# Mixer input weights: the load of a pair's first unit issued two pairs ahead, from the middle of a pair's queue order

## The diff under test

The load of B's weights for the next pair moves to the head of the step. The load of A's weights for the next pair is no longer issued there: each step instead loads A for the pair after the next, behind the `CSE` loads and `WO` of A, as soon as GpSimd has made `WL` of A for the next pair. `WO` of A moves from behind the differences to ahead of this load, and so ahead of them. The A weights of pair 1 are issued before the loop. The last steps are peeled by one more, since the wrap of the unit number needs a constant. No engine other than SyncE has different instructions, apart from that peeling.

```diff
--- before.py
+++ after.py
@@ -1006,13 +1006,15 @@
         def turns(eng, step, close):
 
             step(Turn(eng, 0), 0, None)
-            with eng.Fori(0, PAIR - 2) as k:
+            with eng.Fori(0, PAIR - 3) as k:
                 step(Turn(eng, k + 1), 0, 0)
+            step(Turn(eng, PAIR - 2), 0, 0)
             step(Turn(eng, PAIR - 1), 0, 0)
             step(Turn(eng, PAIR), 1, 0)
             step(Turn(eng, PAIR + 1), 1, 1, opening=True)
-            with eng.Fori(0, PAIR - 3) as k:
+            with eng.Fori(0, PAIR - 4) as k:
                 step(Turn(eng, k + (PAIR + 2)), 1, 1)
+            step(Turn(eng, LAST - 1), 1, 1)
             step(Turn(eng, LAST), 1, 1, more=False)
             step(Turn(eng, LAST + 1), None, 1, more=False)
             close(1)
@@ -1058,18 +1060,20 @@
             sp.wait_ge(sem("csm_stored"), 16 * 8)
             sp.wait_ge(sem("csd_stored"), 16)
             load_differences(0, 0)
+            sp.wait_ge(sem("m_wl"), 1 + CREDIT)
+            load_zx(0, 2)
 
             def step(t, front, back, more=True, opening=False):
                 if front is None:
                     return
                 b = front
 
-                def next_zx(par):
-                    sp.wait_ge(sem("m_wl"), t.at(par))
+                def next_zx(u, ahead):
+                    sp.wait_ge(sem("m_wl"), t.at(u))
                     if isinstance(t.g, int):
-                        load_zx(par, (2 * t.g + 2 + par) % UNITS)
+                        load_zx(u % 2, (2 * (t.g + ahead) + u % 2) % UNITS)
                     else:
-                        load_zx(par, t.tile(b, 2 + par))
+                        load_zx(u % 2, t.tile(b, 2 * ahead + u % 2))
 
                 def load_cse(par):
                     sp.wait_ge(sem("m_e"), t.at(par - 2))
@@ -1082,18 +1086,19 @@
                                  a["w_out"][ds(t.tile(b, par), 1), :, :].squeeze(0)).then_inc(sem(f"wo_loaded{par}"), 16)
 
                 if more:
-                    next_zx(0)
+                    next_zx(B, 1)
                 load_cse(0)
                 load_cse(1)
+                load_wo(0)
+                if more and not (isinstance(t.g, int) and t.g + 2 > LAST):
+                    next_zx(A + 2, 2)
                 if more:
-                    next_zx(1)
                     sp.wait_ge(sem("m_d"), t.head(B, 1))
                     if isinstance(t.g, int):
                         after = t.g + 1
                         load_differences(after // PAIR, 2 * (after % PAIR))
                     else:
                         load_differences(b, t.tile(b, 2))
-                load_wo(0)
                 load_wo(1)
 
             turns(sp, step, lambda b: None)
```

## The computation

```python
zxbcdt = hidden_states @ W_in                 # (2, 512, 256) @ (256, 8512)
z, xbc, dt = ...                              # 4096, 4352 and 64 columns
xbc = _causal_conv1d(xbc, conv_w, conv_b)     # 4 taps, then silu
x, Bm, Cm = ...                               # x: 64 heads of 64
dt = softplus(dt + dt_bias)
y = _ssd(x, dt, A, Bm, Cm, CHUNK) + D * x     # chunks of 128
yg = y * silu(z)
yn = yg * rsqrt(mean(yg * yg) + EPS) * norm_w
return yn @ W_out                             # 4096 -> 256
```

## The kernel as it stood

| | |
|---|---|
| median of three runs | 1072.07 us |
| the profiled execution's own time | 1067.16 us |
| its span | 1065.3 us |
| granted clock of TensorE, mean over the span | 0.909 |
| TensorE busy, 800 to 900 us | 94.10 us |
| VectorE busy, 800 to 900 us | 88.89 us |
| ScalarE busy, 800 to 900 us | 67.95 us |
| GpSimd busy, 800 to 900 us | 41.02 us |
| granted clock, 800 to 900 us | 1.00 |
| DMA share and rate, 800 to 900 us | 0.22, 73 GB/s |

### One profiled run, no edit

One profiled execution on the slowest core, in us unless ns is written; L12 is line 12 of the kernel. 1 busy time (PEld: TensorE's weight loads), 2 busy tenths in 40 slices (PEclk: granted clock), 3 DMA queues, 4 the chain that ended last, 5 costly groups with the idle time before them and its releaser, 6 DMA issues. The chain is left out here.

```text
span 1065.3 us, 18312 instructions
## 1 busy us (share of the span) xinstructions
PE 874.2 (82%) x5344; PEld 702.2 (66%) x5344; DVE 797.3 (75%) x1292; ACT 570.1 (54%) x974; POOL 416.9 (39%) x356
## 2 busy tenths in 40 slices
PE   4836677786795568999989999999999999998695
PEld 3733467675684346777767777777777777777484
DVE  4994442489655648898989888888988889888654
ACT  2512222143553437666676666767666666766273
POOL 2443332034465113343434444344443434343474
PEclk8977665699897869999999999999999999999898
DMA  5011522100001112121222222122222212221001
GB/s 192 1 45 29 65 40 31 55 5 1 1 0 40 29 57 78 68 83 56 78 68 79 73 72 79 61 77 67 78 73 69 82 58 83 63 79 40 0 1 40
DMA packets 71617, 58.49 MB, mean 55 GB/s; under 512 B 37344, under 2 KB 53472, under 8 KB 71456
## 3 DMA queue, kind: packets, MB, share of 16 engines
q1 hardware_dynamic: 71584, 58.08, 18.6%
HBM read 53.61 MB, written 4.46 MB: 55 GB/s over the span
## 5 line engine op out<-in xcount | busy, mean ns | idle before, releaser
L1499 POOL TENSOR_TENSOR HL<-arena,HH 128x512 fp32r<-128x512 f32 x64 | 72.9, 1139 | 278.6 <-ACT HH L1392 240.1
L1555 DVE SCALAR_TENSOR_TENSOR arena<-ps,arena 128x511 f32<-128x511 f32 (+2 forms) x192 | 143.6, 748 | 46.4 <-ACT arena L1400 29.9
L1574 DVE TENSOR_TENSOR arena<-arena 128x384 f32<-128x384 f32 (+2 forms) x192 | 131.4, 739 | 32.1 <-ACT arena L1436 32.1
L1517 POOL TENSOR_TENSOR arena<-arena 128x512 f32<-128x512 f32 x64 | 85.8, 1341 | 111.1 <-DVE arena L1605 111.1
L1325 PE MATMUL ps<-arena 128*128 128x256 f32 x512 | 127.1, 390 | 0.4 <-DVE arena L1605 0.4
L1270 PE MATMUL ps<-XH,HH 128*128 128x512 f32 x256 | 113.5, 443 | 3.6 <-POOL HL L1499 3.6
L1406 ACT ACTIVATE arena<-ps 128x512 f32<-128x512 f32 x128 | 75.7, 592 | 67.3 <-PE ps L1290 67.3
L1563 DVE TENSOR_TENSOR arena<-arena 128x512 f32<-128x512 f32 x128 | 110.3, 862 | 0.0
L424 PE MATMUL ps<-XH,ring 128*128 128x512 f32 x224 | 90.6, 405 | 18.5 <-DVE arena L518 14.5
L1325 PEld LDWEIGHTS ps<-arena 128*128 128x128 f32 x512 | 91.6, 189 | 19.4 <-issue 5.3
L1270 PE MATMUL ps<-XL,HH 128*128 128x512 f32 x256 | 101.8, 397 | 0.0
(11 more groups left out here) (211 smaller groups left out, 1924.1 us busy)
## 6 DMA issues: line engine op xcount, KB each, us to landing
arena<-in_w_zx SPq DMA_DIRECT2D x64, 256.0 KB, 4.4
arena<-cs_rows SPq DMA_DIRECT2D x64, 256.0 KB
arena<-in_w_out SPq DMA_DIRECT2D x64, 128.0 KB, 4.3
W<-in_w SPq DMA_DIRECT2D x1, 2304.0 KB, 10.3
arena<-in_w_gu SPq DMA_DIRECT2D x1, 1536.0 KB, 15.6
feature_rows<-arena SPq DMA_DIRECT2D x8, 192.0 KB, 2.6
arena<-feature_rows SPq DMA_DIRECT2D x24, 64.0 KB, 3.0
X<-in_x SPq DMA_DIRECT2D x1, 1024.0 KB, 5.9
```

Source lines behind the costliest of these rows:

```text
L1499: pool.tensor_tensor(WL[:, u % 2, :, :], WZX[:, u % 2, :, :], WH[:, u % 2, :, :].bitcast(fp32), ALU.subtract).then_inc(sem("m_wl"), 1)
L1517: pool.tensor_tensor(YQ, YG[:, u % 2, :], YG[:, u % 2, :], ALU.mult).then_inc(sem("m_sq"), 1)
L1555: dve.scalar_tensor_tensor(CV[:, u, s:SEQ], ps[:, BX, 0:SEQ - s], CVP[:, ds(t.tile(front, u), 1), TAPS - 1 - s:TAPS - s].squeeze(1), CV[:, ...
L1574: ins = dve.tensor_tensor(XW[:, u, lo:lo + n, :].rearrange("p c (h e) -> p c h e", h=2), blocks(XTK[:, u, 0:n * P]), D6[:, front, lo:lo + ...
```

## Timing with the edit

The kernel now needs 2.6% less time.

The changed kernel takes 1043.94 us (median of four runs, 1041.77 to 1047.38) against 1071.64 us before (1070.08 to 1075.48): a ratio of 0.974, 95% interval 0.970 to 0.978. The profiled execution took 1041.77 us, its span fell from 1065.3 to 1039.7 us. The issues of the `CSE` loads mark the steps: from the first to the last of the 32, before 389.22 to 966.42 us, after 388.50 to 940.82 us. So a pair took 577.20 / 31 = 18.62 us and takes 552.32 / 31 = 17.82 us, and these 24.9 us are nearly all of the 25.6 us by which the span fell.

The account below looks back on a forecast made before the run. TensorE nearly full (94.10 of 100 us), VectorE close behind, both stopping for ScalarE. Gains of about 0.7 (VectorE) to at most 1.2 us (TensorE) a pair over about 30 pairs give 21 to 36 us; 23 taken: 1049 us, range 1036 to 1064.

Parts of the forecast that it names:

- its place behind the two loads of decay rows: Mixer loop: B's load, issued at 801.62 us behind the decay loads, keeps ScalarE waiting until 813.6; issue it some 8 us earlier.
- the first unit's greater distance: Load queue: moving A's load a pair ahead takes nothing off the path by itself.
- to clear the place at the head of the step: Load queue: A's move frees the quiet place, where its load was issued at 793.9 us, for B's load.
- ScalarE's wait of 2.4 us a pair for the weights: ScalarE, before rounding a pair's weights: waits 57.9 us over 24 pairs, 2.4 us each, which should vanish.
- TensorE's stop for the exponentials: TensorE, following ScalarE's wait: 30.8 / 25 = 1.2 us a pair, the most to be gained on its side.
- VectorE's two stops: VectorE, following ScalarE's wait: 1.0 and 0.5 us, together 1.5 us, not all of which it keeps.
- VectorE loses some 0.8 us a pair again: VectorE's second set of products, moved up about 1 us, falls on GpSimd's remainder pass; may lose some 0.8 us.
- 0.7 us a pair were to stay on VectorE's side: VectorE: about 0.7 us a pair left of its 1.5 us after the loss beside GpSimd's pass.
- the deduction for the small loads of the decay differences: Difference loads, now behind A's output weights and load, may become a new short wait; so 23 us from 21 to 36.

## Review

### Why the prediction was right, and what it mis-sized

**The main cause.** The kernel got faster because the load of the second unit's input weights left its place behind the two loads of decay rows. There it took about 12 us to land (instead of 2.7) and held ScalarE, and through it VectorE and TensorE, once in each of some 30 pairs. With that load alone moved to the head of the step, and the first unit's load left one pair ahead, the kernel took 1045.29 us, ratio 0.972 to the kernel before; the whole change has 0.974. This was forecast, as was that the first unit's greater distance takes nothing off by itself: with the whole change except that the second unit's load stays behind the decay loads, the kernel took 1082.22 us, ratio 1.006. The prediction gave the first unit's move one use, to clear the place at the head of the step. That wasn't needed: with both loads there, each landed within 3.5 us.

**Why the place was slow.** The prediction called the load slow because it stood right behind the decay loads, and left the reason open. Those read two rows and broadcast each to 64 partitions; their 512 KB then run at 50 GB/s with a DMA share of 0.13, two engines of 16, for 10 us. The second unit's load uses all 16 engines, and its parts on these two come last: 14 of 16 had landed after 5.6 us, the last two after 11.8 and 12.0 us. With as many bytes read from 128 rows (the kernel then leaves out the decays themselves), and no load moved, the kernel took 1044.83 us. The place is slow because of two busy engines, not because of the bytes.

**The size.** The forecast was 1049 us, 23 us less than before; measured were 1043.94 us, 28 us less by the medians, and 25.6 us less in the span. Its steps were:

- ScalarE's wait of 2.4 us a pair for the weights vanishes. It did: no such wait is left in the loop.
- TensorE's stop for the exponentials, 1.2 us a pair, and VectorE's two stops, together 1.5 us, are what can be gained. All three are gone but for the start and the switch of the batch. TensorE got a new stop of 0.5 us a pair, until ScalarE has copied the first unit's transposed x.
- VectorE loses some 0.8 us a pair again, since its second set of products moves beside GpSimd's remainder pass. Measured: six products took 4.12 us before, 4.93 us after, and 4.05 us with that pass cut to 16 of its 512 columns (which leaves out the rest of the remainder), and that kernel took 1030.86 us. So VectorE set the pair. The same cut in the kernel before, where VectorE stood idle beside the pass, brought 0.998 (0.996 to 1.001), nothing that can be measured.
- So 0.7 us a pair were to stay on VectorE's side, 21 us over 30 pairs. It was 0.80 us: 18.62 us a pair before, 17.82 after, 24.9 us over 31 pairs. The loss was a little smaller than the 0.8 us put down for it: over all 32 pairs VectorE's products grew by (154.1 - 131.4) / 32 = 0.71 us a pair.
- The step that was off is the deduction for the small loads of the decay differences. They were feared to land too late, and 23 us was therefore taken from near the low end of 21 to 36. In the changed kernel TensorE waited for them once, for 0.3 us. What held the gain near the low end was VectorE, whose 0.7 us a pair already make the 21 us. So the 23 us lay close to the measured 25.6 for another reason than the one given, which is partly luck. With the second unit's load behind the decay loads as well, TensorE did wait for the small loads, 24.4 us in 25 pairs; the change takes that load from ahead of them as it adds another.

The Trainium skill, "SBUF — State Buffer", section "Who interferes with whom", calls the pair of ports that VectorE and GpSimd share an exclusive lock, and says that an instruction of VectorE with two inputs from SBUF contends with one of GpSimd that reads SBUF, while one with at most one such input does not. The trace agrees in kind: the products read both inputs from SBUF and lose 0.88 us (4.93 - 4.05) to a pass of 1.14 us, and the taps, one input of which comes from PSUM, take 2.53 us for three beside two passes of GpSimd and 2.52 us without any.

### What to carry to other kernels

In an in-order load queue, look at what a late load stands behind. Here a broadcast of two rows, at a DMA share of 0.13 for 10 us, held the full-width load behind it for 12.0 us instead of 2.7, and two cures brought the same: to issue the wanted load ahead of it, or to read from 128 rows instead of two. Price such a gain by the stops of the engines that set the pair and not by the wait that is removed (2.4 us here, for 0.8 gained), and look whether an engine that closes its gap slides beside a pass of GpSimd. A load two steps ahead was worth nothing here, where one step ahead already landed in time.

### What the runs showed that was not expected

Steps with constant indices are shorter than those in the hardware loop, once VectorE sets the pair. The step that begins at 655.21 us in the changed kernel is written out and lasts to 672.53 us, 17.32 us; the loop's step from 799.65 to 817.39 us lasts 17.74 us. The three taps, whose coefficient is indexed by a register in the loop, span 2.31 us in the written-out step and 2.53 in the loop, twice a step, which is the 0.44 us (timelines of VectorE, one set of each):

```profile
661.95 2.31 DVE L1560 SCALAR_TENSOR_TENSOR arena<-ps,arena 128x511 f32<-128x511 f32 x3
```

```profile
806.17 2.53 DVE L1560 SCALAR_TENSOR_TENSOR arena<-ps,arena 128x511 f32<-128x511 f32 x3
```

The instructions themselves are no shorter: VectorE is busy for 17.04 us in the one step and 17.02 in the other (third busy time of each row below). What the loop adds are gaps between the taps.

```profile
655.21:672.53 17.32, 17.18 (x113) 13.65 (x112) 17.04 (x25) 12.56 (x23) 8.08 (x6) 1.00 0.24 78
799.65:817.39 17.74, 17.21 (x113) 13.64 (x116) 17.02 (x25) 12.55 (x23) 7.53 (x6) 1.00 0.25 77
```

That the register is the reason was not tried on its own. The change writes out one more step per batch, which by this would be 2 x 0.42 = 0.8 us, but no gain of it shows: from the first to the last issue of the `CSE` loads the changed kernel takes 552.32 us, and the kernel with both loads at the head, which has two steps fewer written out, 941.78 - 389.47 = 552.31 us.
